# Layer 0 attention: keys and values of two groups of heads projected by one matmul

## What was changed

Two neighbouring groups of heads (0 and 1, or 2 and 3) are projected by one matmul with their 128 weight columns as they lie in `wt`; the weights doubled by GpSimd in `wk_dup` are gone. Keys of the even group come out on partitions 0 to 63, those of the odd group on 64 to 127. So the odd group's float16 keys stand in the upper half of `kst` and their rest in the lower, the even group's the other way round, and the second half of the positions of an odd group lies in the memory of `wk_dup`. The slots that carry a projection go from 12 to 8 per 32. ScalarE and VectorE treat the two groups of a bank one after the other. Not shown: the waits elsewhere whose counts follow the new numbering, and the semaphore that goes.

```diff
@@ -244,7 +244,13 @@
         fourth_region = flat2[:, 0:T * BANK].rearrange("p (u q) -> p u q", q=BANK)
         V = flat2[:, T * BANK:T * BANK + NKV * T * D].rearrange("p (g u d) -> p g u d", g=NKV, d=D)
         outs = flat2[:, 12 * BANK:14 * BANK].rearrange("p (a q) -> p a q", a=2)
-        far_keys = flat2[:, 14 * BANK:16 * BANK].bitcast(F16).rearrange("p (g k) -> p g k", g=NKV)
+        far_even = flat2[D:P, 14 * BANK:15 * BANK].bitcast(F16).rearrange("p (g k) -> p g k", g=NKV // 2)
+        far_odd = wk_dup[0:D].rearrange("p k c -> p (k c)").bitcast(F16).rearrange("p (g k) -> p g k", g=NKV // 2)
+
+        def far_keys(g):
+
+            return (far_odd if g % 2 else far_even)[:, g // 2, :]
+
         q_whole = flat2[:, 14 * BANK:16 * BANK].rearrange("p (a q) -> p a q", a=2)
 
         hmids = [spare[:, i * F0 // P * BANK:(i + 1) * F0 // P * BANK].rearrange("p (f t) -> p f t", f=F0 // P) for i in range(2)]
...
@@ -285,9 +291,8 @@
 
             return h % 4 // 2, slice(h % 2 * BANK, (h % 2 + 1) * BANK)
 
-        SHARED = {1: ("key", 2, 1), 3: ("value", 1, 0), 5: ("key", 3, 0), 7: ("key", 3, 1), 9: ("value", 2, 0),
-                  11: ("value", 3, 0), 21: ("key", 0, 0), 23: ("key", 0, 1), 25: ("key", 1, 0), 27: ("key", 1, 1),
-                  29: ("value", 0, 0), 31: ("key", 2, 0)}
+        SHARED = {1: ("key", 2, 0), 3: ("key", 2, 1), 7: ("value", 2, 0), 9: ("value", 2, 1), 25: ("key", 0, 0), 27: ("key", 0, 1),
+                  29: ("value", 0, 0), 31: ("value", 0, 1)}
 
         UP_AT = {(-11, 2): (1, 0), (-11, 3): (1, 1), (-8, 0): (2, 0), (-8, 1): (2, 1), (-8, 2): (3, 0), (-8, 3): (3, 1),
                  (-6, 0): (4, 0), (-6, 1): (4, 1), (-5, 0): (5, 0), (-5, 1): (5, 1), (-4, 2): (6, 0), (-4, 3): (6, 1),
...
@@ -304,6 +309,18 @@
             what, g, i = SHARED[h % (2 * NH)]
             b = h // (2 * NH) + (1 if h % (2 * NH) > NH else 0)
             return (what, b, g, i) if 0 <= b < B else None
+
+        def shared_count(what, b, g, i):
+
+            return b * 4 + g // 2 * 2 + i + 1
+
+        def near(g):
+
+            return slice(0, D) if g % 2 == 0 else slice(D, P)
+
+        def far(g):
+
+            return near(g + 1)
 
         def pair_asked(h):
 
...
@@ -420,18 +437,11 @@
                                     pattern=[[-1, P]], channel_multiplier=1)
             chain(pool_step, nc.gpsimd.affine_select(out=mask_kq[:], in_=mask_kq[:], compare_op=ALU.is_ge, fill=MASKED,
                                                      base=0, pattern=[[1, P]], channel_multiplier=-1), pool, step)
-            pool.wait_ge(w_copied, 3)
-            for kv in range(NKV):
-                wk = wt[:, col["k"] + kv * D:col["k"] + (kv + 1) * D]
-                nc.gpsimd.tensor_copy(wk_dup[:, kv, 0:D], wk)
-                last = nc.gpsimd.tensor_copy(wk_dup[:, kv, D:P], wk)
-            last.then_inc(wk_ready, 1)
-
...
@@ -686,18 +696,22 @@
                 what, b, g, i = shared_of(h)
                 if what == "key":
                     cols = slice(i * BANK, (i + 1) * BANK)
-                    act.wait_ge(k_psum, (b * NKV + g) * W1B + i + 1)
+                    act.wait_ge(k_psum, shared_count(what, b, g, i))
                     if b:
-                        act.wait_ge(st_psum, ((b - 1) * 2 * NH + NH + 4 * g + 4) * U)
-                    nc.scalar.copy(kst[:, g, cols], ps[:, 7, :])
-                    if i:
-                        nc.scalar.copy(far_keys[D:P, g, :], ps[D:P, 7, :])
-                    nc.scalar.copy(kst2[0:D, g, cols], ps[0:D, 7, :]).then_inc(k_hi, 1)
+                        act.wait_ge(st_psum, ((b - 1) * 2 * NH + NH + 4 * (g + 1) + 4) * U)
+                    for kv in (g, g + 1):
+                        whole = ps[near(kv), 7, :]
+                        nc.scalar.copy(kst[near(kv), kv, cols], whole)
+                        if i:
+                            nc.scalar.copy(far_keys(kv), whole)
+                        last = nc.scalar.copy(kst2[0:D, kv, cols], whole)
+                    last.then_inc(k_hi, 1)
                 else:
-                    act.wait_ge(v_psum, b * NKV + g + 1)
+                    act.wait_ge(v_psum, shared_count(what, b, g, i))
                     if b:
-                        act.wait_ge(pv_psum, ((b - 1) * NH + NH // 2 + 2 * g + 2) * U)
-                    nc.scalar.copy(V[:, g].rearrange("p u d -> p (u d)"), ps[:, 7, :]).then_inc(v_ready, 1)
+                        act.wait_ge(pv_psum, ((b - 1) * NH + NH // 2 + 2 * (g + 1) + 2) * U)
+                    nc.scalar.copy(V[:, g:g + 2, 4 * i:4 * i + 4, :].rearrange("p g u d -> p u g d"),
+                                   ps[:, 7, :].rearrange("p (u g d) -> p u g d", u=4, g=2)).then_inc(v_ready, 1)
 
             def output(k):
 
...
@@ -1023,9 +1037,10 @@
                 if what != "key":
                     return
                 cols = slice(i * BANK, (i + 1) * BANK)
-                dve.wait_ge(k_hi, (b * NKV + g) * W1B + i + 1)
-                nc.vector.tensor_tensor(kst[D:P, g, cols], ps[D:P, 7, :], kst[D:P, g, cols],
-                                        ALU.subtract).then_inc(k_ready, 1)
+                dve.wait_ge(k_hi, shared_count(what, b, g, i))
+                for kv in (g, g + 1):
+                    last = nc.vector.tensor_tensor(kst[far(kv), kv, cols], ps[near(kv), 7, :], kst[near(kv), kv, cols], ALU.subtract)
+                last.then_inc(k_ready, 1)
 
             def maxima(h, t):
 
...
@@ -1480,10 +1495,7 @@
                 for s in (h - 1, h - 2, h - 3, h - 4):
                     if shared_of(s) is not None:
                         what, b, g, i = shared_of(s)
-                        if what == "key":
-                            pe.wait_ge(k_ready, (b * NKV + g) * W1B + i + 1)
-                        else:
-                            pe.wait_ge(v_ready, b * NKV + g + 1)
+                        pe.wait_ge(k_ready if what == "key" else v_ready, shared_count(what, b, g, i))
                         break
 
             def bank_turned(h):
...
@@ -1500,13 +1512,13 @@
                 bank_turned(h)
                 pe.wait_ge(perm_ready, b + 1)
                 if what == "key":
-                    nc.tensor.matmul(ps[:, 7, :], wk_dup[:, g, :], hperm[:, i * BANK:(i + 1) * BANK], start=True,
-                                     stop=True).then_inc(k_psum, 1)
+                    nc.tensor.matmul(ps[:, 7, :], wt[:, col["k"] + g * D:col["k"] + (g + 2) * D], hperm[:, i * BANK:(i + 1) * BANK],
+                                     start=True, stop=True).then_inc(k_psum, 1)
                 else:
-                    wv = wt[:, col["v"] + g * D:col["v"] + (g + 1) * D]
-                    for u in range(U):
-                        last = nc.tensor.matmul(ps[:, 7, u * D:(u + 1) * D], hperm[:, u * P:(u + 1) * P], wv, start=True,
-                                                stop=True)
+                    wv = wt[:, col["v"] + g * D:col["v"] + (g + 2) * D]
+                    for u in range(4):
+                        last = nc.tensor.matmul(ps[:, 7, u * P:(u + 1) * P], hperm[:, (4 * i + u) * P:(4 * i + u + 1) * P], wv,
+                                                start=True, stop=True)
                     last.then_inc(v_psum, 1)
 
             def queries(h):
...
@@ -1526,12 +1538,12 @@
                 i, cols = q_place(h)
                 if t == 0:
                     pe.wait_ge(q_hi, h + 1)
-                    pe.wait_ge(k_ready, (b * NKV + g + 1) * W1B)
+                    pe.wait_ge(k_ready, shared_count("key", b, g, 1))
                 if h or t:
                     pe.wait_ge(s_max, h * HALF + t)
                 tile = slice(cols.start + t * P, cols.start + (t + 1) * P)
-                nc.tensor.matmul(ps[:, 0, :], qhi[i][0:D, tile], kst[0:D, g, 0:BANK], start=True, stop=True)
-                nc.tensor.matmul(ps[:, 1, :], qhi[i][D:P, tile], far_keys[D:P, g, :], start=True, stop=True).then_inc(s_psum, 1)
+                nc.tensor.matmul(ps[:, 0, :], qhi[i][near(g), tile], kst[near(g), g, 0:BANK], start=True, stop=True)
+                nc.tensor.matmul(ps[:, 1, :], qhi[i][far(g), tile], far_keys(g), start=True, stop=True).then_inc(s_psum, 1)
 
             def turn_maxima(h):
 
...
@@ -1582,8 +1594,9 @@
             def products(k, u):
 
                 b, head, g, half = head_of(2 * k)
+                if u % 4 == 0:
+                    pe.wait_ge(v_ready, shared_count("value", b, g, u // 4))
                 if u == 0:
-                    pe.wait_ge(v_ready, b * NKV + g + 1)
                     if k:
                         pe.wait_ge(o_ready, k)
                 pe.wait_ge(p_ready, (2 * k + 1) * 4 + u // 2 + 1)
...
```

(11 more changed lines are left out.)

## The program it belongs to

```python
h = _dynamic_conv(hidden_states, w_kgen, b_kgen, w_conv, b_conv)   # B=4, S=1024, 128 channels
q = (x @ w_q.T).reshape(B, S, NH, HD).transpose(0, 2, 1, 3)        # x is h; NH=16, HD=64
k = (x @ w_k.T).reshape(B, S, NKV, HD).transpose(0, 2, 1, 3)       # NKV=4
v = (x @ w_v.T).reshape(B, S, NKV, HD).transpose(0, 2, 1, 3)
k = jnp.repeat(k, n_rep, axis=1)                                   # n_rep=4
v = jnp.repeat(v, n_rep, axis=1)
kc = k.reshape(B, NH, C, SPLIT, HD)                                # chunks of SPLIT=64 keys
vc = v.reshape(B, NH, C, SPLIT, HD)
scores = jnp.einsum('bhqd,bhckd->bhcqk', q, kc) * scale
w = jax.nn.softmax(scores, axis=-1)                                # softmax inside each chunk
chunk_out = jnp.einsum('bhcqk,bhckd->bhcqd', w, vc)
sum_w = w.sum(axis=-1, keepdims=True)
combined = (chunk_out * sum_w).sum(axis=2)
total = sum_w.sum(axis=2)
out = (combined / (total + 1e-09)).transpose(0, 2, 1, 3).reshape(B, S, NH * HD) @ w_o.T
```

## The kernel as it stood

| | before |
|---|---|
| median of three runs | 2668.28 us |
| profiled execution: its time | 2666.43 us |
| span in the profile | 2664.7 us |
| TensorE busy | 2510.6 us (94%) |
| VectorE busy | 2209.0 us (83%) |
| ScalarE busy | 1795.5 us (67%) |
| GpSimd busy | 1668.9 us (63%) |

### Its profile

One profiled execution on the slowest core, in us unless ns is written; L12 is line 12 of the kernel. 1 busy time (PEld: TensorE's weight loads), 2 busy tenths in 40 slices (PEclk: granted clock), 3 DMA queues, 4 the chain that ended last, 5 costly groups with the idle time before them and its releaser, 6 DMA issues.

```text
span 2664.7 us, 45015 instructions
## 1 busy us (share of the span) xinstructions
PE 2510.6 (94%) x15496; PEld 1166.2 (44%) x15496; DVE 2209.0 (83%) x2596; ACT 1795.5 (67%) x3520; POOL 1668.9 (63%) x1429
## 2 busy tenths in 40 slices
PE   6899999999999999999999998999998899898987
PEld 3344444444344444444444435666675333343433
DVE  5488999898998999998989987887987777777774
ACT  5566666666666666676666666778888666666663
POOL 1288998888988888988889885000002555455455
PEclk9999999999999999999999999999999999999999
DMA  4000000000000000000000002000000000000000
GB/s 100 0 1 1 1 1 1 1 1 1 1 1 1 1 1 1 1 1 1 1 1 1 1 1 65 1 9 2 1 2 1 1 1 9 1 9 1 9 1 9
DMA packets 29350, 16.36 MB, mean 6 GB/s; under 512 B 8648, under 2 KB 28232, under 8 KB 29128
## 3 DMA queue, kind: packets, MB, share of 16 engines
q1 hardware_dynamic: 29128, 13.49, 2.0%
HBM read 11.39 MB, written 2.10 MB: 5 GB/s over the span
## 4 chain that ended last, share of the span: by engine, by line
PE 77%; DVE 11%; ACT 7%; issue 5%; POOL 0%; DMA 0%; SPq 0%; DVEq 0%; ACTq 0%; POOLq 0%
PE ps L1591 17%; PE ps L1556 8%; PE ps L1557 7%; PE ps L1533 6%; PE ps L1579 5%; PE ps L1922 4%; PE ps L1519 2%; PE ps L1692 2%; DVE big L1049 2%; PE ps L1654 2%; PE ps L1656 2%; PE ps L1655 2%; PE ps L1569 2%; PE ps L1633 2%; PE ps L1635 2%
## 5 line engine op out<-in xcount | busy, mean ns | idle before, releaser
L455 POOL TENSOR_TENSOR att_t<-att_t,big 128x512 f32<-128x512 f32 x768 | 989.9, 1289 | 124.3 <-ACT big L682 14.2
L682 ACT ACTIVATE big<-ps 128x512 f32<-128x512 f32 x1024 | 556.1, 595 | 297.4 <-PE ps L1557 294.3
L1035 DVE TENSOR_REDUCE negm<-ps 128x16 f32<-128x1024 f32 x512 | 617.7, 1206 | 35.9 <-PE ps L1534 34.7
L1049 DVE TENSOR_TENSOR big<-big,ps 128x1024 f32<-128x1024 f32 x512 | 610.7, 1214 | 29.8 <-PE ps L1579 28.9
L1591 PE MATMUL ps<-big 128*64 128x512 f32 x2048 | 496.6, 606 | 0.0
L1556 PE MATMUL ps<-qhi,kst 128*128 128x512 f16 x1024 | 392.8, 384 | 5.5 <-ACT big L682 4.7
L1557 PE MATMUL ps<-q,kst 128*128 128x512 f16 x1024 | 390.1, 381 | 0.0
L536 POOL TENSOR_TENSOR att_t<-att_t,vbd 128x512 f32<-128x512 f32 (+1 forms) x192 | 195.7, 1048 | 154.7 <-ACT vbd L895 154.6
L1273 DVE TENSOR_REDUCE negm<-ps 128x1 f32<-128x128 f32 (+7 forms) x256 | 189.3, 752 | 75.4 <-PE ps L1761 71.3
L674 ACT ACTIVATE q<-ps 32x128 f16<-32x128 f32 x512 | 136.6, 267 | 156.4 <-PE ps L1544 151.9
L444 POOL TENSOR_TENSOR q<-big,qhi 64x512 f16<-64x512 f32 x128 | 147.5, 1152 | 147.5 <-ACT qhi L664 147.1
(11 more groups left out here) (246 smaller groups left out, 4668.8 us busy)
## 6 DMA issues: line engine op xcount, KB each, us to landing
x_sb<-in_L_attn_hidden_states SPq DMA_DIRECT2D x4, 512.0 KB, 4.9
big<-in_L_ffn_W SPq DMA_DIRECT2D x8, 256.0 KB, 3.0
big<-in_L_ffn_w SPq DMA_DIRECT2D x4, 512.0 KB, 5.9
big<-in_L_ffn_w SPq DMA_DIRECT2D x8, 256.0 KB, 6.3
out_x<-x_sb SPq DMA_DIRECT2D x4, 512.0 KB, 3.2
big<-in_L_attn_Wqkv SPq DMA_DIRECT2D x1, 768.0 KB, 7.7
big<-in_L_attn_w_q SPq DMA_DIRECT2D x1, 512.0 KB, 5.3
big<-in_L_attn_w_o SPq DMA_DIRECT2D x1, 512.0 KB, 7.2
```

What stands on the lines that cost most here:

```text
L455: last = nc.gpsimd.tensor_tensor(w, e[:, 0] if u == 1 else w, e[:, u], ALU.add)
L682: nc.scalar.activation(weights_of(h)[:, u, :], ps[:, 2 + u % 2, :], ACT.Exp).then_inc(e_ready, 1)
L1035: nc.vector.tensor_reduce(negm[h % 2][:, t, 0:16], s_ps.rearrange("p (u c r) -> p c u r", u=U, c=NCH), mybir.AxisListType.XY, ALU.max, neg ...
L1049: nc.vector.tensor_tensor(e, e, ps[:, 5, :].unsqueeze(1).to_broadcast([P, 2, BANK]), ALU.mult).then_inc(p_ready, 1)
```

## Timing with the edit

About level: a run takes 0.48% more time than it did.

The changed kernel takes 2681.05 us (median of five runs, 2679.0 to 2682.87) against 2668.31 us for the kernel before: 1.0048 times as long, with a 95% interval of 1.0034 to 1.0063. It is 12.7 us slower, where 8 to 11 us less were forecast.

The account below looks back on a forecast made before the run. TensorE's order of work was taken as the clock of layer 0 attention, VectorE following closely. About 29 us of TensorE work removed minus 21 us given back in key slots left 8 us gained: 2657 us, between 2643 and 2672.

Parts of the forecast that it names:

- The work taken from TensorE: Layer 0 attention: 16 fewer key projections give about 15 us, sixteen value groups at 0.9 us less another 14; about 29 us.
- The price of an ordinary key slot: Bunched copies delay VectorE's maxima: score matmul about 2.1 us later in second-half key slots; 0.9 us estimated in first-half ones.
- The step that failed: Layer 0 attention's full stretch: seven second-half key slots at 2.1 us and seven first-half at 0.9 give back 21 us.
- The strongest way to the other side: Late exponentials behind ScalarE's copies: 14 key slots lose 3 us, not 1.5; 42 us against 29, 2681 us; slower 0.14.

## Looking back

### Why the prediction was wrong

Slots are numbered within a sequence of 32, so that slots 36, 68 and 100 of the whole layer are the slots 4 of sequences 1, 2 and 3; the time of a slot runs from the transpose of the maxima in it to that in the next.

The main cause is the chain of copies that VectorE waits for. In the changed kernel ScalarE signals VectorE only after all four or six copies of a key slot, and VectorE's next maxima, which TensorE needs, come late in every key slot. With nothing changed but that the two copies VectorE needs come first and are signalled at once, and that the others are made after them from SBUF, the kernel took 2651.82 us instead of 2681.05, and TensorE's wait for the maxima fell from 35.8 to 17.0 us. These 29 us (27 us by the ratios to the kernel before) are more than the 13 us that the change lost.

**The work taken from TensorE: right.** The prediction said that a removed key projection is worth 0.95 us and that 8 passes of 128 columns take 0.9 us less than 16 passes of 64, 29 us together. Slots that lost a key group went from 12.05 to 11.19 us, the one that lost 16 value passes from 12.97 to 11.19, and the one that kept 8 of them to 12.08. Over all slots that is about 27 us (22.8 us in slots that became shorter, 0.8 us ahead of the first transpose, and four times 0.9 us in slot 3, where the saving is hidden under its stall).

**The price of an ordinary key slot: right in size, and only in part by the path named.** It said 0.9 us after a group of keys for the first half of the positions and 2.1 us after one for the second half, the latter because VectorE's next maxima come late. Measured were 0.96 us (slot 26: 12.12 against 11.16) and 2.16 us (slot 27 1.20, slot 28 0.96). For seven of each that is 21.8 us, where the prediction had 21. But the 2.16 us are two waits: 1.15 us for the exponentials behind the six copies, and 0.84 us for the maxima. The sum named only the second. With the copies reordered the second wait went and the first grew to 1.31 us, so that the two slots together took only 0.8 us less (13.42 and 11.16 against 13.25 and 12.12).

**The step that failed: "Seven slots of each kind lie in the full stretch: 7 x 2.1 + 7 x 0.9 = 21 us given back."** It priced all second-half key slots alike. The new list of slots moves such a group into slot 3, where a values group had been, and VectorE adds the gated output there. A values group gives VectorE nothing to do; a double key group makes it wait 2.16 us and work 1.39 us ahead of the addition. The slots after it, slots 4 of sequences 1 to 3, took 16.78, 17.38 and 16.89 us where an ordinary one takes 12.12: 14.7 us that the sum did not have. Of the 4.66 us in the first of them 2.4 are a longer wait (3.21 against 0.84 us) and 2.1 are the next 12 passes over the values, which took 4.92 instead of 2.80 us. No run moved the key group itself out of slot 3: that it is the meeting which costs rests on these times, on the excess leaving slots 4 with the addition, and on its going when VectorE's wait for the copies goes.

**The clock was not in the sum.** TensorE stood idle from 542.2 to 545.4 us. The granted clock had been 1.00 over 536 to 540 us; it was 0.93 over 540 to 544, where it fell, 0.50 (1.2 of 2.4 GHz) over 544 to 548, and 0.71 over 548 to 552. The page "TensorE: Matmul & The Clock Gate" of the Trainium skill, in "Part 1: The HAM clock gate", says that the throttled state is the default and that activity releases it. This trace agrees as far as it goes: the clock fell in the idle time and rose again after TensorE had worked. The lower clock also cost 1.6 us once after slot 27, in sequence 1 (13.76 against 12.12 us, with the same waits of 1.15 and 0.84 us as elsewhere); the other ordinary places had these waits and kept their 12.12 us, and no run shows what decides between them. In the first slot 4 the lower clock made about 2 of the 4.7 us, and the wait the rest.

**The balance.** About 27 us came off; 21.8 us went to ordinary key slots, 14.7 to slot 3, 1.6 to the slow passes after slot 27, and some 3 us to the first slots of sequence 0, where the granted clock was low in both kernels (0.83 before and 0.80 after over 100 to 150 us), and to small differences. That leaves 14 us lost by the last transpose of the layer, which starts at 1603.4 us instead of 1589.2.

**The strongest way to the other side had the size and not the mechanism.** It named 2681 us, with every key slot losing 3 us because the exponentials behind the copies are late. That 2681.05 us were measured is luck: 2.16 and 0.96 us were lost in ordinary key slots, and the rest in three places. With the copies reordered those exponentials were as late as before (15.9 us of waits against 13.5), and 29 us came back. They still cost something: such a slot was 13.42 us against 12.05, about 1.4 us for each of seven.

**What moving the addition showed.** With the addition one slot later and the copies as in the change the kernel took 2682.18 us: slots 4 of sequences 1 to 3 fell to 13.76, 12.12 and 12.12 us and the next ones gained 4.5 to 4.8 us, because there the addition meets the layer norm's mean. With the copies reordered as well it took 2668.54 us; of the 16.7 us more than without the later addition 16.4 lie in these three next slots. So the stall is not peculiar to keys. It goes with the time from VectorE's being free to its next maximum, in which it waits or does other work:

| where | that time | what TensorE lost |
|---|---|---|
| kernel before, a single first-half key group moved beside the addition | 2.1 us | 0.65 us or less in the slot after |
| change with the copies reordered, slot 3 | 2.8 us | nothing in the slot after; 1.31 us of wait for exponentials ahead of it |
| change, ordinary second-half key slot | 3.6 us | 0.96 us in the slot after, and 1.6 us of lower clock in one place |
| change, addition moved beside the mean, both orders of the copies | 4.5 to 4.6 us | 4.5 to 5.9 us, with passes at the lower clock each time |
| change, slot 3 | 6.0 us | 5.6 to 6.2 us, with passes at the lower clock each time |

That the length of this time decides is argued from these points; between the values of the table no run was made, and TensorE's own lateness differs between the rows.

### What to carry to other kernels

When fewer matmuls feed the same number of copies, the work behind each bank is bunched, so price the chain in the slot it lands in, together with whatever else an in-order engine does there. Let the producer signal as soon as the consumer on the critical path has its input, and make the remaining copies afterwards from SBUF; here that turned a loss of 12.7 us into a gain of 14.4 us, each against the kernel before of its own series. Before counting a moved piece of work as free, look at both places: what the slot it leaves had been spared, and what already stands in the slot it enters.

### What the runs showed of the hardware

The second operation of the gated addition, a VectorE addition whose operands and result all lie in SBUF, took 0.69 us in slot 35 (slot 3 of sequence 1) of the kernel with the copies reordered, where GpSimd was idle between 533.22 and 534.79 us, and 1.75 us in the changed kernel, while GpSimd was adding:

```profile
541.01 2.68 POOL L465 TENSOR_TENSOR att_t<-att_t,big 128x512 f32<-128x512 f32 x2 [1.45 <-ACT big L692]
```

The page "SBUF — State Buffer" of the Trainium skill, in "SBUF: two separate sides", says that VectorE and GpSimd share a pair of ports as an exclusive lock, kept for the whole instruction by whichever starts first, and that an instruction of VectorE with two SBUF inputs needs it against one of GpSimd that reads SBUF. The trace fits it: the addition began at 542.50 and ended at 544.25, 0.56 us after GpSimd's second one ended by the profile. The other order is seen in the kernel before with a key group moved beside the addition. There VectorE's addition began first and took 0.69 us, and that of GpSimd took 1.74 us instead of 1.27:

```profile
538.96 0.69 DVE L1060 TENSOR_TENSOR x_sb<-x_sb,vbd 128x512 f32<-128x512 f32 x1
539.04 1.74 POOL L455 TENSOR_TENSOR att_t<-att_t,big 128x512 f32<-128x512 f32 x1
```

The lock would explain 1.06 us of VectorE's delay in each of the three slots 3 of the changed kernel, and so up to 3.2 of the 29 us; no run was made to isolate it.

TensorE's time for a pass of a value projection did not depend on its columns: passes of 64 and of 128 columns both started 0.112 us apart, the first of a group excepted (0.160 and 0.213 us).
